# A blocked window-attention scan: the next block's first sweep is issued ahead of the convergence flag's load

## The chip, the core and the metric

The kernel runs on one core of a Trainium2 chip. The metric is the device time of one execution in microseconds (us); smaller is better. TensorE (PE) multiplies matrices into PSUM, VectorE (DVE) and ScalarE (ACT) work element by element, GpSimd (POOL) does small work on SBUF, SyncE (SP) issues DMA transfers. Each engine runs its own instruction stream; semaphores order them.

## The reference

A windowed attention with a recurrence is followed by two layer norms and a mixture of experts. The recurrence is what matters here: each new value is a softmax-weighted sum of the 64 values before it and a zero row, and enters the window of the next step.

```python
def step(buf, q_i):                      # buf: the last 64 values of each of 4 batches
    ki = jnp.concatenate([buf, jnp.zeros((B, 1, D))], axis=1)
    scores = jnp.einsum('bwd,d->bw', q_i[:, None, :] * ki, w2_w) + w2_b[0]
    alpha = jax.nn.softmax(scores, axis=1)
    v_i = jnp.einsum('bwd,bw->bd', ki, alpha)
    return jnp.concatenate([buf[:, 1:, :], v_i[:, None, :]], axis=1), v_i
_, vs = jax.lax.scan(step, init_buf, qs)
y = jnp.tanh(v_local) * feature + feature        # then layer norms, router, 8 experts, a last norm
```

There are 4 batches of 2048 steps with 256 channels.

## The kernel before

The program has four stages: a preparation up to some 97 us of the span, the scan up to some 1045 us, the routing of tokens to experts, and the experts with the last norm. The change touches the scan alone.

The scan goes over 64 blocks of 32 steps; the 4 batches of a block lie side by side on the 128 partitions. Blocks 4 to 61 are a loop of 29 rounds of two blocks each, written out for either parity `p`, with a few blocks ahead of it and behind it. Values are kept as coefficients over the first 64 rows (`R`, `Ct`). Within a block the 32 new steps depend on each other, so the block is solved by sweeps: a sweep turns the scores in `ps_na` into weights (`Ein`, an exponential on ACT, L961), scales the rows in `ps_nb` by one over the sum (`X`, DVE L1135 and L1139), and multiplies weights and rows on PE into the other pair of PSUM banks (`weigh_a`, `weigh_b`), on top of a constant part (`const_a`, `const_b`) that stems from the older blocks. A product in float32 is two passes in the profile. There are always 6 sweeps (`FIXED`); then `compare` finds the largest change of the last one, and the flag (is it over the tolerance?) goes DVE, PE (`flag_sum`, a sum over partitions), DVE (`flag_out`), memory. PE, ACT and DVE each read it into a register (`load_flag`) and branch: if it is set, a While loop does two more sweeps, compares again and reads the flag again; if not, the next block begins.

Beside the sweeps of block n the engines prepare block n + 1. PE: `prep_window` (scores of the window, 8 passes on 64 rows), `prep_shift` (turns the shifts, behind sweep 1), `prep_old0`, `prep_zero`, `prep_const_a` and `prep_const_b` in the gaps of the later sweeps. DVE takes the maximum of the window's scores (`prep_max`, L1168); POOL makes shifts of it in a chain of three (`shifts`, L400, L402, L404, which writes `Dn`), and PE's `prep_shift` waits for the last (`step_ready`). When the block is solved, `turn_coefs` (L676) and a copy (L1150) give `Ct`, `old1_scores` makes the scores against the newest block, ACT makes weights `Eold[1]` of them (L958), and DVE copies the newest rows into `R` (L1154). The first sweep of the next block is the product of these two on top of `first_const`; before the change it stands at the head of `sweeps`, behind the flag's branch. After it ACT and DVE keep its sums as `Asb` (L976, L1192), the constant part of the later sweeps.

All matmuls are issued through one helper and so stand at L505 in the profile; they are told apart by their operands:

- `bank<-init,Ct` are `values`, whose second half is the last PE work ahead of the flag's load; `bank<-Ct,sblk` is `prep_window`
- `bank<-R,Eold` is the first sweep, and again the part of sweep 1 that the newest block gives
- `bank<-Apart,cst` and `bank<-Asb,cst` are the constant parts
- `bank<-X,Ein` are the later sweeps; `bank<-R,Ein` occurs only in the While loop
- `bank<-cst,shift_b` is `prep_shift`

Every fourth block, SP stores the finished rows of four blocks (L323, 512 KB) to memory.

## Time and profile before

| | |
|---|---|
| median of 3 runs | 2156.61 us (2155.76 to 2158.57) |
| the profiled execution's own time | 2162.24 us |
| its span | 2160.4 us |
| mean granted TensorE clock | 0.872 of full speed |
| PE busy | 1724.0 us (80%) |
| DVE, POOL, ACT busy | 1060.5, 728.1, 637.6 us |
| chain that ended last | PE 73%, issue 11%, POOL 7%, DVE 5% |

The span is the time between the first and the last recorded instruction; about 2 us of the execution lie around it. Busy time of PE is modelled from pipelined matmuls, so a busy PE may run at half of its clock: the granted clock says which. Instructions that only touch registers, branch, wait for a semaphore or load the flag are not in the rows; where an engine waits on them, the idle time in brackets says "issue".

### The profile page before, as it was taken

To read this page: it belongs to the slowest core of one execution; us is meant where nothing else is said; L and a number is where in the kernel's file an instruction comes from. 1 tells how busy PE (TensorE), PEld (TensorE's weight loads), DVE (VectorE), ACT (ScalarE), POOL (GpSimd) and SP (SyncE) were. 2 spreads that over 40 slices of the span, in tenths; PEclk is the share of its full clock that TensorE was granted. 3 is DMA by queue.
4 is the path that set the end of the run, shared out by engine and by line. 5 is a ranking of instruction groups with operands and counts; after the bars stand their busy time and mean duration, and the time that the engine had idled before them with its cause. 6 is when DMAs were issued, how large, how long until landed. Compare 5 with 4: busy or idle time off the path is not lost.

```text
span 2160.4 us, 39750 instructions
## 1 busy us (share of the span) xinstructions
PE 1724.0 (80%) x11923; PEld 1446.8 (67%) x11923; DVE 1060.5 (49%) x3154; ACT 637.6 (30%) x1565; POOL 728.1 (34%) x1170
## 2 busy tenths in 40 slices
PE   5688889899898989899567999999999999991000
PEld 4576777777777777777345788788878788881000
DVE  2144444444444444444496554555454555444665
ACT  2422223222223222323201334344334443440000
POOL 1122334333333333333304231313131322106876
PEclk9888888888888888989688999999999999995555
DMA  5500000000000000000000121212122121105444
GB/s 129 145 13 10 0 10 10 10 10 10 10 10 10 10 10 10 10 0 10 20 0 29 41 82 54 79 40 82 47 79 77 51 79 50 49 20 174 127 127 125
DMA packets 81656, 100.40 MB, mean 46 GB/s; under 512 B 16985, under 2 KB 71074, under 8 KB 81442
## 3 DMA queue, kind: packets, MB, share of 16 engines
q1 hardware_dynamic: 69282, 65.75, 9.8%
q0 software_dynamic: 12288, 33.57, 5.4%
q8 instruction: 45, 0.74, 0.1%
q14 instruction: 41, 0.34, 0.1%
HBM read 65.74 MB, written 33.56 MB: 46 GB/s over the span
## 4 chain that ended last, share of the span: by engine, by line
PE 73%; issue 11%; POOL 7%; DVE 5%; ACT 2%; DMA 1%; ACTq 0%; POOLq 0%; SPq 0%; DVEq 0%
PE bank L505 71%; POOL wbuf L483 5%; DVE h_low L1374 1%; ACT h_high L1050 1%; PE bank L574 1%; PE bank L676 1%; DVE w_low L1362 1%; PE bank L847 1%; ACT arena L909 1%; POOL rstd_out L496 0%; DVE dT_high L1352 0%; DVE dT_low L1355 0%; DMA bqcol<-in_L_attn_wq_b 0%; DVE dT L1285 0%; POOL w_both L451 0%
## 5 line engine op out<-in xcount | busy, mean ns | idle before, releaser
L505 PE MATMUL bank<-w_both,h_high 128*128 128x512 f32 x1024 | 370.2, 403 | 28.9 <-DVE h_low L1374 16.8
L1055 ACT ACTIVATE arena<-bank,b1T 128x512 f32<-128x512 f32 x256 | 176.5, 689 | 547.3 <-PE bank L505 547.1
L1374 DVE TENSOR_TENSOR h_low<-arena,h_high 128x512 fp32r<-128x512 f32 x256 | 202.9, 805 | 231.3 <-ACT h_high L1050 231.2
L458 POOL DMA_INDIRECT stage<-x_rows,slot_token x128 | 138.0, 1078 | 517.0 <-PE bank L847 387.4
L505 PE MATMUL bank<-w_both,h_low 128*128 128x256 f32 x1024 | 289.4, 283 | 0.0
L961 ACT ACTIVATE Ein<-bank,col 128x128 f32<-128x128 f32 x322 | 118.2, 367 | 486.3 <-DVE col L1135 473.8
L505 PEld LDWEIGHTS bank<-w_both,h_high 128*128 128x128 f32 x1024 | 194.8, 190 | 79.0 <-DVE h_low L1374 22.1
L505 PE MATMUL bank<-X,Ein 128*128 128x132 f32 (+1 forms) x1140 | 222.0, 318 | 2.2 <-DVE X L1139 2.0
L505 PE MATMUL bank<-dT_high,w_high 128*128 128x512 f32 x512 | 200.4, 391 | 5.4 <-POOL w_both L451 3.5
L505 PE MATMUL bank<-dT_high,w_low 128*128 128x512 f32 x512 | 200.5, 392 | 0.0
L505 PE MATMUL bank<-dT_low,w_high 128*128 128x512 f32 x512 | 200.0, 391 | 0.0
L505 PEld LDWEIGHTS bank<-w_both,h_low 128*128 128x128 f32 x1024 | 196.5, 192 | 0.0
L505 PEld LDWEIGHTS bank<-X,Ein 128*128 128x128 f32 x1140 | 182.9, 223 | 10.6 <-ACT Ein L961 3.2
L1135 DVE RECIPROCAL col<-bank 128x1 f32<-128x1 f32 x384 | 64.5, 168 | 236.6 <-PE bank L505 235.1
L505 PE MATMUL bank<-R,Eold 128*128 128x132 f32 x744 | 170.9, 354 | 1.6 <-issue 1.4
L483 POOL DMA_INDIRECT wbuf<-expert_out,slot_get x128 | 132.4, 1034 | 117.0 <-DMA expert_out<-orow 78.8
L505 PE MATMUL bank<-Asb,cst 128*128 128x97 f32 (+1 forms) x940 | 168.3, 302 | 3.2 <-issue 3.2
L1050 ACT CAST h_high<-arena 128x512 fp32r<-128x512 f32 x256 | 153.2, 611 | 0.0
L505 PEld LDWEIGHTS bank<-Asb,cst 128*128 128x128 f32 x940 | 147.7, 219 | 4.7 <-issue 4.7
L505 PEld LDWEIGHTS bank<-R,Eold 128*128 128x128 f32 x744 | 141.1, 255 | 10.9 <-issue 5.9
L1384 DVE TENSOR_TENSOR orow<-bank,b_sb 128x256 f32<-128x256 f32 x128 | 53.8, 421 | 147.2 <-PE bank L505 147.2
L1139 DVE TENSOR_SCALAR X<-bank,col 128x96 f32<-128x96 f32 x316 | 100.3, 317 | 47.3 <-PE bank L505 24.2
(174 smaller groups left out, 2818.1 us busy)
## 6 DMA issues: line engine op xcount, KB each, us to landing
wbuf<-in_L_ffn_w SPq DMA_DIRECT2D x16, 1024.0 KB, 8.0
expert_out<-orow SPq DMA_DIRECT2D x32, 512.0 KB, 2.9
stage<-in_L_attn_feature SPq DMA_DIRECT2D x64, 128.0 KB, 2.5
x_rows<-xs SPq DMA_DIRECT2D x16, 512.0 KB
out<-stage SPq DMA_DIRECT2D x64, 128.0 KB, 2.6
xs<-x_rows SPq DMA_DIRECT2D x8, 512.0 KB, 9.4
stage<-x_rows,slot_token POOLq DMA_INDIRECT x128, 2.9
wbuf<-expert_out,slot_get POOLq DMA_INDIRECT x128, 2.9
```

What stands on the lines that cost most here:

```text
L458: pool.indirect_dma_start(stage[j % 2][:, t, :], None, x1d, bass.IndirectOffsetOnAxis(ap=slot_token[:, n:n + 1], axis=0), bounds_check=NT ...
L483: pool.indirect_dma_start(gat[j % NR][:, k, :], None, ffn, bass.IndirectOffsetOnAxis(ap=slot_get[:, k, j:j + 1], axis=0), bounds_check=SLO ...
L505: return pe.matmul(o, l, r, start=start, stop=stop, **kw)
L574: last = pe.transpose(ps_xt[:, kc * P:(kc + 1) * P], x1s[:, kc * P:(kc + 1) * P], ident)
L676: pe.transpose(ps_ct, R[p][:, 0:W], ident).then_inc(ct_psum, 1)
L961: act.activation(Ein[k % 2][:].rearrange("p (b i) -> p b i", b=B), ps_na[k % 2][:, 0:AB].rearrange("p (b i) -> p b i", b=B)[:, :, 0:S], AC ...
L1050: act.copy(h_high[:, m, :], h_raw[:, m, :]).then_inc(h_rounded, 1)
L1055: act.activation(h_raw[:, m, :], ps_h[m % len(ps_h)][:], ACT.Relu, bias=b1T[:, bass.ds(e, 1), m:m + 1].rearrange("p o m -> p (o m)")).then ...
L1135: v.reciprocal(rz, z_sum).then_inc(recip_done, 1)
L1139: return v.tensor_scalar(dst[:, 0:GX], ps_nb[k % 2][:, 0:GX], rz, None, ALU.mult)
L1374: v.tensor_tensor(h_low[:, m, :], h_raw[:, m, :], h_high[:, m, :].bitcast(F32), ALU.subtract).then_inc(h_ready, 1)
L1384: v.tensor_tensor(orow[s % 2][:, t, :], ps_o[t % 2][:, D:2 * D], b2_sb[:, bass.ds(u * 2 + p, 1), :].rearrange("p o d -> p (o d)"), ALU.add ...
```

## The change

The first sweep of block n + 1 leaves the head of `sweeps` and is issued at the end of block n, ahead of `load_flag`, on PE (`first_sweep`), DVE (`first_rows`) and ACT (`first_weights`). Its weights and rows go to buffers of their own (`Efirst`, `Xfirst`, views of `hot`, which the scan doesn't use), and it has semaphores of its own. `old1_scores` now stands ahead of `flag_sum`; `prep_window` of the next block stands ahead of the flag's load too, and DVE copies `Ct` ahead of the flag's last step. What would overwrite data that a repeat still needs stands behind the flag: the copies into `Asb` and `prep_max`. Where a repeat comes, the first sweep is made again at its end.

```diff
+            def first_sweep(slot, c):
+                pe.wait_ge(r1_ready, c)
+                pe.wait_ge(e1_ready, c)
+                mm(ps_na0[:, 0:AB].rearrange("p (b i) -> p b i", b=B), Eold[1][:], every(R[slot][:, W:GX + 1]), start=False).then_inc(first_a, 1)
+                mm(ps_nb0[:, 0:GX + 1], Eold[1][:], R[slot][:, 0:GX + 1], start=False).then_inc(first_b, 1)
             def sweeps(n, p, prep):
...
-                if prep:
-                    prep_window(n, 1 - p)
-                pe.wait_ge(r1_ready, c)
-                pe.wait_ge(e1_ready, c)
-                weigh_a(0, Eold[1][:], R[slot])
-                weigh_b(0, Eold[1][:], R[slot])
                 const_a(1, Apart)
                 const_b(1, Apart)
                 weigh_a(1, Eold[1][:], R[slot], False, False)
                 weigh_b(1, Eold[1][:], R[slot], False, False)
...
+                        pe.wait_ge(x_first, c)
+                        pe.wait_ge(e_first, c)
+                        weigh_a(1, Efirst[:], Xfirst)
+                        weigh_b(1, Efirst[:], Xfirst)
...
                     first_const()
+                    old1_scores(n, 1 - p, c + 1)
                 flag_sum(c)
-                if prep:
-                    old1_scores(n, 1 - p, c + 1)
-                else:
-                    hold(pe, "pe", ct_ready, c + 1)
+                if scanned(n + 2):
+                    prep_window(n + 1, p)
...
                 values(n - 1, 1 - p, 1)
+                if prep:
+                    first_sweep(p, c + 1)
                 pe.reg_mov(left, PAIRS)
                 load_flag(c)
...
+            def first_weights(c):
+                act.wait_ge(first_recip, c)
+                act.activation(Efirst[:].rearrange("p (b i) -> p b i", b=B),
+                               ps_na0[:, 0:AB].rearrange("p (b i) -> p b i", b=B)[:, :, 0:S], ACT.Exp, scale=rz_first
+                               ).then_inc(e_first, 1)
...
+            def first_rows(c):
+                v.wait_ge(first_a, c)
+                v.reciprocal(rz_first, ps_na0[:, S:S + 1]).then_inc(first_recip, 1)
+                v.wait_ge(first_recip, c)
+                v.wait_ge(first_b, c)
+                v.tensor_scalar(Xfirst[:, 0:GX], ps_nb0[:, 0:GX], rz_first, None, ALU.mult).then_inc(x_first, 1)
...
             def scan_block(n, p):
...
+                v.tensor_copy(Asb[:, AB:ALEN], ps_nb0[:, 0:GX + 1]).then_inc(b_kept, 1)
                 if prep:
-                    prep_max(n)
-                for k in range(FIXED):
+                    prep_max(n, checks(v, n, extra) + 1)
+                for k in range(1, FIXED):
...
                 compare(c, p)
+                if prep:
+                    old1_rows(p, c + 1)
                 flag_out(c)
                 if prep:
-                    old1_rows(p, c + 1)
+                    first_rows(c + 1)
                 v.reg_mov(left, PAIRS)
                 load_flag(c)
```

How the order of instructions moves is shown at two places. The first is PE at the end of a block, from the constant part of the next block's first sweep to the flag's load (`col` is the flag's column; bank2 and bank6 hold the first sweep). Before:

```order
L505 MATMUL bank6<-Apart,cst 128x97
L661 ISA
L505 MATMUL bank3<-cst,col 1x1 [waits dmax_ready]
L249 REGISTER_ALU [waits apart_ready]
L505 MATMUL bank1<-sblk1,Ct 128x128 [waits ct_ready]
L505 MATMUL bank5<-sblk1,Ct 32x32 x4
L505 MATMUL bank4<-init,Ct 32x128 x4
L658 TENSOR_LOAD flag [waits flag_ready]
```

With the change:

```order
L510 MATMUL bank6<-Apart,cst 128x97
L254 ISA [waits apart_ready]
L510 MATMUL bank1<-sblk1,Ct 128x128 [waits ct_ready]
L510 MATMUL bank5<-sblk1,Ct 32x32 x4
L510 MATMUL bank3<-cst,col 1x1 [waits dmax_ready]
L254 REGISTER_ALU
L510 MATMUL bank0<-Ct,sblk0 32x64 [waits sblk_ready]
L510 MATMUL bank0<-Ct,sblk0 32x64 x3
L510 MATMUL bank4<-init,Ct 32x128 x4
L510 MATMUL bank2<-R0,Eold1 128x132 [waits e1_ready,r1_ready]
L510 MATMUL bank6<-R0,Eold1 128x97
L663 TENSOR_LOAD flag [waits flag_ready]
```

`old1_scores` has moved ahead of `flag_sum`, and `prep_window` and the first sweep have come in ahead of the load, which now stands behind the wait for `e1_ready` and `r1_ready`.

The second is DVE at the head of the next block, from its first instructions behind the flag's load. Before:

```order
L1168 TENSOR_REDUCE col<-bank0 128x1 [waits win_scored]
L1184 REGISTER_ALU
L1135 RECIPROCAL col<-bank2 128x1 [waits a_psum]
L1136 REGISTER_ALU
L1186 REGISTER_ALU [waits recip_done]
L1139 TENSOR_SCALAR X0<-bank6,col 128x96 [waits b_psum]
L1192 COPY Asb<-bank6 128x97
L1126 TENSOR_SCALAR tn<-y,mv,rstd 128x256 [waits z_done,ln_rs0]
```

With the change:

```order
L1210 COPY Asb<-bank6 128x97
L1485 ISA
L1198 TENSOR_REDUCE col<-bank0 128x1 [waits win_scored]
L1215 REGISTER_ALU
L1158 RECIPROCAL col<-bank3 128x1 [waits a_psum]
L1159 REGISTER_ALU
L1217 REGISTER_ALU [waits recip_done]
L1162 TENSOR_SCALAR X1<-bank7,col 128x96 [waits b_psum]
L1149 TENSOR_SCALAR tn<-y,mv,rstd 128x256 [waits z_done,ln_rs0]
```

Before, the maximum for `shifts` comes first and the copy into `Asb` last; now the copy comes first, and the maximum behind it. The reciprocal and the scaling of the first sweep are gone from here: they stand ahead of the flag's load, and the pair shown is that of sweep 1. `norm_y` (`tn<-y`) comes a sweep later.

## Rows read from the trace of the kernel before

**Rows 1.** The page: PE's busy time, and the granted clock in 40 slices.

```profile
PE 1724.0 (80%) x11923; PEld 1446.8 (67%) x11923; DVE 1060.5 (49%) x3154; ACT 637.6 (30%) x1565; POOL 728.1 (34%) x1170
...
PEclk9888888888888888989688999999999999995555
```

**Rows 2.** PE's instructions on `Ct`: what ended the idle time before them (us, times).

```profile
  issue: 62.5, 60
```

**Rows 3.** Windows from flag to flag: length, then busy time by engine; PEclk last but two.

```profile
423.60:436.01 12.41, 11.37 (x120) 9.48 (x123) 6.88 (x28) 4.32 (x16) 5.53 (x13) 1.00 0.00 0
436.01:450.48 14.47, 13.01 (x119) 11.13 (x123) 6.55 (x28) 4.31 (x16) 5.53 (x13) 0.88 0.02 7
450.48:466.38 15.90, 14.25 (x119) 12.09 (x123) 6.50 (x28) 4.32 (x16) 5.68 (x13) 0.79 0.08 27
...
480.81:494.87 14.06, 13.02 (x119) 11.14 (x123) 6.47 (x28) 4.32 (x16) 5.63 (x13) 0.88 0.00 0
494.87:510.65 15.78, 14.34 (x119) 12.17 (x123) 6.55 (x28) 4.31 (x16) 5.62 (x13) 0.78 0.02 6
510.65:525.31 14.66, 13.02 (x119) 11.10 (x123) 6.47 (x28) 4.32 (x16) 5.53 (x13) 0.88 0.08 29
```

**Rows 4.** Timeline of a block's start at full clock: start, duration, engine, instruction [idle before].

```profile
423.53 0.42 PE L505 MATMUL bank<-init,Ct 64*32 64x128 f32 x8
423.67 0.19 DVE L1154 COPY R<-bank 128x32 f32<-128x32 f32 x1 [0.50 <-PE bank L505]
...
424.64 0.32 PE L505 MATMUL bank<-Ct,sblk 64*32 64x64 f32 x8 [0.68 <-issue]
...
424.95 0.66 PE L505 MATMUL bank<-R,Eold 128*128 128x132 f32 x4
425.01 0.22 DVE L1168 TENSOR_REDUCE col<-bank 128x1 f32<-128x64 f32 x1 [1.15 <-PE bank L505]
...
425.45 0.61 PE L505 MATMUL bank<-Apart,cst 128*128 128x132 f32 x4
425.45 0.17 DVE L1135 RECIPROCAL col<-bank 128x1 f32<-128x1 f32 x1 [0.22 <-PE bank L505]
...
425.75 0.32 DVE L1139 TENSOR_SCALAR X<-bank,col 128x96 f32<-128x96 f32 x1
...
425.98 0.25 DVE L1192 COPY Asb<-bank 128x97 f32<-128x97 f32 x1
...
426.50 0.38 POOL L404 TENSOR_SCALAR Dn<-cst,shift_b 128x32 f32<-128x32 f32 x1 [0.20 <-POOL shift_b L402]
...
427.33 0.38 PE L505 MATMUL bank<-cst,shift_b 128*4 128x128 f32 x2
```

**Rows 5.** Timeline of a block's start at half clock, four blocks later.

```profile
482.89 1.07 PE L505 MATMUL bank<-Apart,cst 128*128 128x132 f32 x4
...
483.71 0.47 POOL L404 TENSOR_SCALAR Dn<-cst,shift_b 128x32 f32<-128x32 f32 x1 [0.20 <-POOL shift_b L402]
...
486.19 0.38 PE L505 MATMUL bank<-cst,shift_b 128*4 128x128 f32 x2
```

**Rows 6.** Timeline around the flag in a block where SP stores rows.

```profile
509.44 0.36 SPq L323 DMA_DIRECT2D x_rows<-xs  x1
...
512.28 0.32 PE L505 MATMUL bank<-Ct,sblk 64*32 64x64 f32 x8 [1.29 <-issue]
```

**Rows 7.** Timeline of PE behind the flag where the loop goes round.

```profile
526.74 0.44 PE L505 MATMUL bank<-Ct,sblk 64*32 64x64 f32 x8 [1.09 <-issue]
```

**Rows 8.** Timeline of DVE across the flag where a repeat follows.

```profile
142.63 0.19 DVE L1154 COPY R<-bank 128x32 f32<-128x32 f32 x1 [0.50 <-PE bank L505]
...
143.51 0.32 DVE L1139 TENSOR_SCALAR R<-bank,col 128x96 f32<-128x96 f32 x1 [0.68 <-DVE R L1154]
```

**Rows 9.** What waited for POOL's L404 (`Dn`), in all of the scan (us, times).

```profile
  PE bank L505: 1.3, 1
```

**Rows 10.** PE's groups by form in the scan: the While loop's own product, two passes each.

```profile
L505 PE MATMUL bank<-R,Ein 128*128 128x132 f32 x12 | 3.2, 348 | 0.2
```

102 lines of the change are left out of this document (57 added, 45 removed).

## The prediction

> **What bounds the kernel now.** I read the page first: PE is busy for 80% of the span, and the granted clock is near 9 tenths through the scan and lower at the end alone [rows 1]. The scan is thus a PE stage that sometimes runs at half clock. Next I asked what PE waits for in it. Ahead of `prep_window`, the first matmul behind the flag, 62.5 us in 60 waits end in nothing but "issue" [rows 2]: that is the flag's way into a register and the branch, 1.04 us in a block. Nothing of DVE, ACT or POOL stands between the flag and the next matmul, and behind it PE has no wait for the first sweep's own results.
>
> Then I cut the scan into blocks from flag to flag [rows 3]. The reader is to see three kinds: 12.41 us at full clock throughout; 14.06 to 14.66 us at 0.88; 15.78 and 15.90 us at 0.78. Of eight consecutive blocks one is of the first kind, five of the second (two not shown, of 14.43 and 14.36 us) and two of the third; they add up to 116.07 us, 14.51 us a block. A fall to half clock costs 14.06 - 12.41 = 1.65 us, and where it lasts longer 15.78 - 14.47 = 1.3 us more. The clock falls after the stop at the flag, and the longest low stretches belong to blocks in which PE stood still again soon.
>
> The stop itself has three sizes: 0.68 us [rows 4], 1.09 us where the loop goes round [rows 7], and 1.29 us in every fourth block, where SP's store of finished rows was issued just before [rows 6]. Two of four blocks go round, so the mean is (0.68 + 1.09 + 1.29 + 1.09) / 4 = 1.04 us.
>
> **The change, part by part.**
>
> *What is moved ahead of the flag on PE.* Two pieces, `prep_window` (0.32 us) and the first sweep (0.66 us) [rows 4], leave the place behind the load and stand ahead of it. PE's work stays the same, so nothing is saved by the move alone; only what PE stands still can shrink. The load now stands behind the first sweep's wait for `R`, which DVE copies at 423.67 for 0.19 us, while `values` starts at 423.53 [rows 4]: the load is issued some 0.5 us later than before. From the first matmul of the last piece ahead of the flag to the first behind it, it took 424.64 - 423.53 = 1.11 us with 0.42 us of work in it [rows 4]. With the first sweep as last piece I take the same 1.11 us with 0.66 us in it. The stop would shrink by 0.24 us if the load overlaps as well as it does with `values`, and not at all if it is held back. I take 0.15 us, for 61 blocks: **-9 us** (0 to -15).
>
> *The store's transfer.* It adds 1.29 - 0.68 = 0.61 us to each fourth stop. A load that starts 0.5 us later meets a shorter rest of the transfer. Between none and all of that I take half, 0.3 us in 15 blocks: **-4 us** (0 to -9).
>
> *The order flag, scores, `Ct`.* `old1_scores` changes place with `flag_sum`, and the copy of `Ct` with the flag's last DVE step. PE is at work through this, and the flag has 0.5 us to spare, since the first sweep waits longer for `R`. Nothing; if the cover went, each side is one instruction of DVE (0.15 us).
>
> *The first sweep's results.* Before, its reciprocal and scaling (425.45 and 425.75) run while PE does the constant part and the old part of sweep 1 [rows 4]; PE waits for neither. They move ahead of the flag, and PE still waits for neither. No gain.
>
> *What is moved behind the flag.* DVE now does the scaling of the first sweep, reads the flag, copies `Asb`, and only then takes the maximum that starts POOL's chain to `Dn`, for which PE's `prep_shift` waits. I count from M, the start of the first sweep on PE. Scaling starts at M + 0.80 (425.75 - 424.95) [rows 4]. From a DVE instruction ahead of the flag to the next one behind it: at least 0.88 us (143.51 - 142.63, into the loop) [rows 8], at most 1.34 us (425.01 - 423.67, where DVE also waited for PE) [rows 4]. I take 1.0 us, near the lower end, because the upper holds a wait of another kind. The Trainium skill, "DMA: Bandwidth & Descriptors", section "Latency and other measured facts", puts a floor of about 600 ns under such a register load; an estimate by that page alone would let DVE go on 0.4 us earlier. The row is longer than the floor, and the sum goes by the row. The copy (0.25 us, 425.98) follows: maximum at M + 2.05. From the maximum to the end of `Dn` it is 426.88 - 425.01 = 1.87 us [rows 4], and some 0.1 us until PE goes on: **`prep_shift` can start at M + 4.0** (M + 3.8 to M + 4.35).
>
> PE's side: the constant part starts at M + 1.11, and from there to `prep_shift` it is 427.33 - 425.45 = 1.88 us at full clock [rows 4] and 486.19 - 482.89 = 3.30 us at half clock [rows 5]. So PE arrives **at M + 3.0 or at M + 4.4**. Before, `Dn` was there 427.33 - 426.88 = 0.45 us early at full clock [rows 4] and 486.19 - 484.18 = 2.0 us early at half clock [rows 5], and PE waited for it once in the scan [rows 9]. Now a block that starts at full clock waits 1.0 us (0.8 to 1.35), one at half clock from the start not at all (0.05 to 0.6 us to spare), and one whose clock falls on the way something between. Behind the waiting `prep_shift` stand sweep 2 and all the rest of the block; nothing fills the wait.
>
> *What the new wait does to the clock.* A second stop, two microseconds after the first, falls where the low stretch begins or has begun. Where the rows show PE standing still again early in a low stretch, the stretch is the long one (0.78, 15.78 and 15.90 us) [rows 3]. And the one kind of block that kept its clock now gets the full wait. So I take, of eight blocks, none without a low stretch and four each with one and with the long one, against one, five and two. That is 1.65 + 2 x 1.3 = 4.25 us in eight blocks, 0.53 us a block: **+32 us** for 61. The waits themselves: half of the blocks, 0.6 us on average, 0.3 us a block: **+18 us** (half to one and a half of it).
>
> *Repeats.* The loop's product has 12 passes, so 6 repeats [rows 10]. Each makes `prep_window` and the first sweep again, 0.32 + 0.66 us less what overlaps, and less two constant products: 0.5 us, **+3 us**.
>
> **Sum:** -9 - 4 + 32 + 18 + 3 = +40 us. The profiled execution took 2162.24 us for a span of 2160.4, 5.6 us above the median of 2156.61; its blocks are like each other, so I put the difference on the median: **2197 us**.
>
> **The rivals.**
>
> *The margin holds.* If DVE gets to the maximum half a microsecond earlier than I think, at M + 1.5, `Dn` is there at M + 3.5, and most blocks, which are at half clock for some of the way, don't wait. Against it: the 0.88 us of [rows 8] is already the shortest turn that is shown, and the copy stands in front. For it: most blocks here do start at half clock. Then the shorter stops are left: -9 - 4 + 3 = -10 us, 2147 us.
>
> *The clock stays up.* If a stop of 0.68 - 0.24 = 0.44 us no longer brings the clock down, one block in four loses its low stretch: 15 x 1.65 = 25 us more, 2122 us. The Trainium skill, "TensorE: Matmul & The Clock Gate", section "Loop structure matters more than you think", says that matmuls that follow each other at once keep the clock up. The rows are of two minds: a stop of the same 0.68 us was followed by a block at 1.00 and by one at 0.88 [rows 3, 4].
>
> *A draw.* The wait occurs only in the blocks that had kept their clock, one in eight: 8 x (1.0 + 1.65) = 21 us, less 10 us: 2168 us; with half a wait there and no fall 8 x 0.5 - 10 = -6 us, 2151 us. The middle of this is no change that can be told: a measurement here tells 0.2%, 4.3 us.
>
> *The change doesn't do what it says.* The load could still be issued first or the sweep be held until after it. In the order shown for PE the sweep stands ahead of the load, so I give this nothing of its own.
>
> **How the numbers follow.** The forecast, a new wait at `prep_shift` with longer low stretches, gets 0.70; the margin holds 0.13; the clock stays up 0.07; a draw 0.10, split between no change (0.07) and a little slower (0.03). Slower by over 0.2%: 0.73; within 0.2%: 0.07; faster: 0.20. The forecast's own range is 16 + 9 - 13 + 3 = +15 us (half of the longer stretches and of the waits) to 32 + 27 + 3 = +62 us (waits of one and a half, nothing saved), 2172 to 2219 us. To leave out no more than 2 in 10 I let the range reach down to the first rival: 2145 to 2219 us.
>
> **What would show it.** In the changed profile: the stop ahead of the constant part is 0.45 to 0.65 us in a plain block and under 1.2 us in a store block; `prep_shift`'s matmuls are preceded by an idle time that POOL's `Dn` ends, in a third to two thirds of the blocks, 0.2 to 1.0 us each, where there was one; the maximum starts 2.0 us behind the first sweep; blocks from flag to flag at 0.78 become as many as those at 0.88, and none is at 1.00. The forecast is wrong if `Dn` ends ahead of PE's arrival in most blocks, if PE stands still there but the granted clock of the scan doesn't fall, or if another wait, such as that for `Asb`, comes up in front of it.

## The result and the profile after the change

The changed kernel takes **2096.4 us** (median, 2092.06 to 2101.76, 4 runs) against 2156.19 us (2153.69 to 2158.57): 0.9724 of the time, with a 95% interval of 0.9698 to 0.9750. It is **faster by 2.8%, 60 us**, where the forecast was 41 us slower. The profiled execution took 2101.76 us for a span of 2099.9 us.

The page of the changed kernel, PE's busy time and the granted clock in 40 slices (the scan ends in slice 18 or 19):

```profile
PE 1636.2 (78%) x11971; PEld 1366.3 (65%) x11971; DVE 1053.4 (50%) x3167; ACT 647.4 (31%) x1571; POOL 738.4 (35%) x1170
...
PEclk9876999999999899998598999999999999995555
```

Against [rows 1] PE has 88 us less busy time with 48 instructions more, and the nines of the clock begin in the fifth slice. Windows of the same kernel: two neighbouring blocks from flag to flag, the whole scan, a stretch in which every kernel of this text is in the scan (250 to 900 us), and the first part of the scan, where the repeats are. The columns are length, busy time and count of PE, PEld, DVE, ACT and POOL, then PEclk.

```profile
467.55:480.91 13.36, 11.14 (x115) 9.36 (x116) 6.56 (x29) 4.51 (x16) 5.83 (x13) 1.00 0.00 0
480.91:494.00 13.09, 11.15 (x115) 9.37 (x115) 6.40 (x28) 4.37 (x15) 5.75 (x13) 1.00 0.11 38
...
95.00:975.00 880.00, 749.38 (x7349) 629.12 (x7350) 412.98 (x1790) 282.22 (x947) 347.87 (x790) 0.95 0.04 14
250.00:900.00 650.00, 551.46 (x5618) 463.87 (x5617) 316.33 (x1368) 216.68 (x732) 281.39 (x637) 0.99 0.03 10
100.00:260.00 160.00, 141.00 (x1138) 117.80 (x1139) 64.27 (x283) 41.14 (x134) 37.85 (x90) 0.78 0.08 28
```

Blocks take 13.36 and 13.09 us at a granted clock of 1.00 throughout; of the kinds of [rows 3] only the first, one block in eight, had 1.00, and it took 12.41 us. So a block at full clock has become longer, and nearly every block has full clock. The same three stretches in before (its scan ends later, so the first one is longer):

```profile
95.00:1035.00 940.00, 839.22 (x7302) 710.92 (x7302) 415.77 (x1779) 272.14 (x941) 338.94 (x791) 0.86 0.04 13
250.00:900.00 650.00, 588.12 (x5163) 499.70 (x5165) 295.79 (x1259) 193.86 (x674) 251.24 (x585) 0.87 0.03 9
100.00:260.00 160.00, 138.41 (x1131) 115.85 (x1131) 64.49 (x282) 39.61 (x134) 40.19 (x95) 0.84 0.08 27
```

With the two levels 1.2 and 2.4 GHz a mean of 0.86 over 940 us is 263 us at the lower one, a mean of 0.95 over 880 us is 88 us. Half the work is done in that time, so the 175 us that are gone are worth some **88 us**, an estimate from means of two digits; PE's busy time in the scan goes from 839 to 749 us. Note the last window: up to some 260 us, where the repeats are, this trace of the changed kernel has *less* clock (0.78 against 0.84 in before), and its ninth flag is written 9.7 us later (213.38 against 203.70 us); what it wins, it wins behind that. The first part differs between traces of one and the same order of work, though: stop_longer, below, has 0.87 there and writes its ninth flag at 205.44 us.

The timeline of one block's start in the changed kernel (start, duration, engine, instruction, idle time before it and what ended that), to be read beside [rows 4]; the last row is the next block's stop:

```profile
466.19 0.40 PE L510 MATMUL bank<-init,Ct 64*32 64x128 f32 x8
466.29 0.13 DVE L1189 CAST flag<-bank 1x1 int32<-1x1 f32 x1
...
466.52 0.69 PE L510 MATMUL bank<-R,Eold 128*128 128x132 f32 x4
...
467.32 0.32 DVE L1184 TENSOR_SCALAR hot<-bank,col 128x96 f32<-128x96 f32 x1
467.55 0.68 PE L510 MATMUL bank<-Apart,cst 128*128 128x132 f32 x4 [0.34 <-issue]
...
468.24 0.26 DVE L1210 COPY Asb<-bank 128x97 f32<-128x97 f32 x1 [0.60 <-issue]
...
468.50 0.22 DVE L1198 TENSOR_REDUCE col<-bank 128x1 f32<-128x64 f32 x1
...
468.95 0.31 POOL L405 TENSOR_SCALAR col<-col,w2b_sb 128x1 f32<-128x1 f32 x1 [3.78 <-DVE col L1198]
468.96 0.61 PE L510 MATMUL bank<-Asb,cst 128*128 128x132 f32 x4
...
469.47 0.47 POOL L407 TENSOR_SCALAR shift_b<-mask_b,col 128x5 f32<-128x5 f32 x1 [0.21 <-POOL col L405]
...
470.15 0.38 POOL L409 TENSOR_SCALAR Dn<-cst,shift_b 128x32 f32<-128x32 f32 x1 [0.20 <-POOL shift_b L407]
...
470.67 0.38 PE L510 MATMUL bank<-cst,shift_b 128*4 128x128 f32 x2 [1.09 <-POOL Dn L409]
...
480.91 0.68 PE L510 MATMUL bank<-Apart,cst 128*128 128x132 f32 x4 [0.76 <-issue]
```

The stop has shrunk to 0.34 us in a plain block and 0.76 us where the loop goes round; in a store block it is 0.76 us too. PE's new wait at `prep_shift` is there. What waited for `Dn` in the whole scan of the changed kernel (us, times), where [rows 9] had one wait of 1.3 us:

```profile
who waited for it (us, times):
  PE bank L510: 56.4, 55
```

So the wait that was forecast came, in 55 of 62 places, three times the total that was forecast, and the kernel is faster all the same, because the clock hardly falls any more. The experiments ask why it does not.

### The profile page after: what moved, and what is told of

Read it like the earlier page. It is cut to its first block, busy times and chain, and to the rows that moved or that the text cites. A ratio compares the mean times of both kernels' runs of the same rounds, so it can differ in the third digit from the quotient of the medians.

```text
span 2099.9 us, 39879 instructions
## 1 busy us (share of the span) xinstructions
PE 1636.2 (78%) x11971; PEld 1366.3 (65%) x11971; DVE 1053.4 (50%) x3167; ACT 647.4 (31%) x1571; POOL 738.4 (35%) x1170
## 4 chain that ended last, share of the span: by engine, by line
PE 65%; issue 13%; POOL 10%; DVE 7%; ACT 2%; DVEq 2%; DMA 1%; ACTq 0%; POOLq 0%; SPq 0%
PE bank L510 62%; POOL wbuf L488 5%; ACT h_high L1072 1%; DVE h_low L1408 1%; POOL shift_b L407 1%; POOL Dn L409 1%; PE bank L579 1%; PE bank L681 1%; DVEq L1193 1%; POOL col L405 1%; DVE w_low L1396 1%; PE bank L860 1%; ACT arena L922 1%; DVE col L1198 1%; DVE Asb L1210 1%
## 5 line engine op out<-in xcount | busy, mean ns | idle before, releaser
L1408 DVE TENSOR_TENSOR h_low<-arena,h_high 128x512 fp32r<-128x512 f32 x256 | 198.0, 785 | 233.9 <-ACT h_high L1072 233.7
L974 ACT ACTIVATE Ein<-bank,col 128x128 f32<-128x128 f32 x260 | 95.7, 368 | 301.4 <-DVE col L1158 297.4
L510 PE MATMUL bank<-X,Ein 128*128 128x132 f32 (+1 forms) x892 | 158.4, 293 | 2.8 <-DVE X L1162 1.8
L510 PE MATMUL bank<-Asb,cst 128*128 128x97 f32 (+1 forms) x916 | 153.0, 285 | 1.6 <-issue 1.6
L510 PE MATMUL bank<-R,Eold 128*128 128x132 f32 (+1 forms) x768 | 142.9, 297 | 0.1
L1158 DVE RECIPROCAL col<-bank 128x1 f32<-128x1 f32 x322 | 54.1, 168 | 163.5 <-PE bank L510 160.4
L510 PEld LDWEIGHTS bank<-Asb,cst 128*128 128x128 f32 x916 | 130.6, 200 | 2.4 <-issue 2.4
L510 PEld LDWEIGHTS bank<-X,Ein 128*128 128x128 f32 x892 | 123.7, 194 | 11.2 <-ACT Ein L974 4.3
L405 POOL TENSOR_SCALAR col<-col,w2b_sb 128x1 f32<-128x1 f32 x62 | 19.2, 310 | 302.7 <-DVE col L1198 302.7
L510 PEld LDWEIGHTS bank<-R,Eold 128*128 128x128 f32 x768 | 113.7, 203 | 13.8 <-DVE R L1177 12.8
```

Source lines behind the costliest of these rows:

```text
L405: pool.tensor_scalar(mxb, mx, 0.0, w2b_sb[:], ALU.max, ALU.add).then_inc(win_maxb, 1)
L510: return pe.matmul(o, l, r, start=start, stop=stop, **kw)
L974: act.activation(Ein[k % 2][:].rearrange("p (b i) -> p b i", b=B), ps_na[k % 2][:, 0:AB].rearrange("p (b i) -> p b i", b=B)[:, :, 0:S], AC ...
L1158: v.reciprocal(rz, z_sum).then_inc(recip_done, 1)
L1408: v.tensor_tensor(h_low[:, m, :], h_raw[:, m, :], h_high[:, m, :].bitcast(F32), ALU.subtract).then_inc(h_ready, 1)
```

## The experiments

The theories, as the expectations name them. T1: full-array products next to the stop keep the clock up, small ones on both sides bring it down. T2: the shorter stop alone keeps it up. T3: the new wait at the shift does, by the block's new rhythm. Three more came up on the way: T4, more work in each block, wherever it stands; T5, the work and idle time of the whole block; T6, the whole stretch of small products and stop around the flag, T1 without the condition on the columns used.

Every run changes the order or the work around the flag. The table has all of them: the median time, its ratio to before, the granted clock between 250 and 900 us, how often the trace's clock record falls to the lower level in that stretch, and the stop of a plain block, of one where the loop goes round and of a store block. (The expectations count falls over a slightly longer stretch, in which before has 44 instead of 38.)

| kernel | us | ratio (95%) | clock | falls | stops, us |
|---|---|---|---|---|---|
| before | 2156 | 1 | 0.87 | 38 | 0.68, 1.08, 1.29 |
| changed | 2096.4 | 0.9698 to 0.9750 | 0.99 | 1 | 0.34, 0.76, 0.76 |
| full_beside_stop | 2067.8 | 0.9566 to 0.9609 | 1.00 | 1 | under 0.15, 0.45, 0.63 |
| thin_beside_stop | 2069.6 | 0.9580 to 0.9623 | 1.00 | 1 | under 0.15, 0.57, 0.74 |
| thin_one | 2093.1 | 0.9669 to 0.9723 | 0.95 | 16 | 0.33, 0.73, 0.94 |
| thin_behind | 2117.4 | 0.9798 to 0.9836 | 0.95 | 14 | 0.54, 0.93, 1.15 |
| thin_mid | 2166.1 | 1.0016 to 1.0052 | 0.90 | 25 | 0.68, 1.08, 1.29 |
| tiled_beside_stop | 2160.5 | 0.9991 to 1.0031 | 0.88 | 34 | 0.62, 1.04, 1.15 |
| const_ahead_before | 2091.6 | 0.9679 to 0.9712 | 0.95 | 15 | 0.21, 0.65, 0.86 |
| const_last | 2111.6 | 0.9760 to 0.9828 | 0.90 | 26 | 0.22, 0.62, 0.83 |
| sweep_behind_flag | 2141.7 | 0.9891 to 0.9958 | 0.98 | 3 | 0.49, 0.49, 0.98 |
| window_behind_flag | 2092.8 | 0.9674 to 0.9735 | 0.97 | 12 | 0.55, 0.95, 0.98 |
| both_behind_flag | 2237.7 | 1.0322 to 1.0396 | 0.83 | 21 | 0.5 to 1.2 |
| wait_in_stop | 2084.9 | 0.9640 to 0.9677 | 1.00 | 1 | 0.56, 0.98, 0.94 |
| stop_longer | 2090.5 | 0.9659 to 0.9700 | 0.99 | 1 | 0.34, 0.76, 0.76 |
| max_ahead | 2068.2 | 0.9577 to 0.9612 | 1.00 | 0 | 0.34, 0.76, 0.76 |
| max_and_const_ahead | 2074.9 | 0.9606 to 0.9662 | 1.00 | 0 | under 0.15, 0.49, 0.50 |
| w2b_ahead | 2038.5 | 0.9413 to 0.9455 | 1.00 | 0 | 0.34, 0.76, 0.76 |
| w2b_and_const_ahead | 2021.3 | 0.9350 to 0.9381 | 1.00 | 0 | under 0.15, 0.49, 0.50 |

### Work put into the stop of the kernel before

```diff
 # full_beside_stop, in scan_block of the kernel before
                 values(n - 1, 1 - p, 1)
+                for _ in range(2 if prep else 0):
+                    mm(ps_na0[:, 256:256 + P], ident, const("mask_in"), False, False)
                 pe.reg_mov(left, PAIRS)
 # thin_beside_stop: the same with
+                    mm(ps_na0[0:1, 256:256 + P], one, const("mask_in"), False, False)
```

> The kernel before, with two products of 128 columns added behind the second half of the values, the last work ahead of the flag's load: identity (128x128) as stationary operand, into 128 unused columns of the first sweep's bank. They are about 0.43 us of work a block and use the whole array. Three theories of why the changed kernel is 60 us faster while it waits at the shift in every block. T1, what stands next to the stop: small products (one column, 32 columns) on both sides of it bring the clock down, full-array ones keep it up: expects the granted clock to stay at 1.0 through most of the scan, blocks of 12.6 to 13.0 us instead of 14.5, total 2040 to 2090 us. T2, the shorter stop alone: expects the same here, since the added work lies in the stop and shortens it. T3, the new wait at the shift (another rhythm of the block) keeps the clock up: expects no change of the clock and 0 to 27 us more, 2156 to 2185 us.

> The same two products of 128 columns at the same place, but with a stationary operand of one column, so that one column of the array is used; time taken and length of the stop should be those of the run with the full array. T1 (what stands next to the stop): the clock still falls in nearly every block, 2150 to 2185 us. T2 (the shorter stop alone): the same as with the full array, clock up, 2040 to 2090 us. T3 (the wait at the shift): no change of the clock, 2156 to 2185 us.

Both gave the same time, 2068 and 2070 us: **useless work in the stop makes the kernel before faster by 4%**, more than the change does. T1 in its first form, that full-array products are needed, fell: one column of the array does as well. So did T3, since these kernels have no wait at the shift. The timeline of thin_beside_stop around the flag where the loop goes round, and its stretch of 250 to 900 us:

```profile
439.57 0.42 PE L505 MATMUL bank<-init,Ct 64*32 64x128 f32 x8
439.93 0.60 PE L505 MATMUL bank<-cst 128*1 128x128 f32 x4
441.09 0.32 PE L505 MATMUL bank<-Ct,sblk 64*32 64x64 f32 x8 [0.57 <-issue]
```

```profile
250.00:900.00 650.00, 606.00 (x6004) 496.74 (x6002) 350.90 (x1415) 218.12 (x759) 279.64 (x658) 1.00 0.03 10
```

The added products stand where PE stood still, the stop is 0.57 instead of 1.08 us, and the clock is 1.00. Up to here the shorter stop (T2) explains everything. The next four test it: half the work in the stop, the same work directly behind the load, the same work in mid-block, and work of another shape.

```diff
 # thin_one: one product instead of two
+                if prep:
+                    mm(ps_na0[0:1, 256:256 + P], one, const("mask_in"), False, False)
 # thin_behind: at the head of sweeps, behind the load
+                for _ in range(2):
+                    mm(ps_na0[0:1, 256:256 + P], one, const("mask_in"), False, False)
                 if prep:
                     prep_window(n, 1 - p)
 # thin_mid: in sweep 3, behind prep_old0
+                    if k == 2:
+                        for _ in range(2):
+                            mm(ps_nb1[0:1, 256:256 + P], one, const("mask_in"), False, False)
 # tiled_beside_stop: ahead of the load, shaped like the values
+                for b in range(B if prep else 0):
+                    mm(ps_na0[S * b:S * (b + 1), 256:256 + P],
+                       Ct[0:W, 1 - p, S * b:S * (b + 1)], init[:, b, 0:P], False, False)
```

> The kernel before with one product of 128 columns and a one-column stationary operand at the end of the work ahead of the flag's load, where two of them brought 2156 us to 2070. The stops should be 0.5, 0.9 and 1.1 us, between those of before (0.68, 1.09, 1.29) and those with two (about 0.1, 0.6, 0.7). If it is the length of the stop: a part of the falls stays, 2080 to 2135 us. If any work at the end keeps the clock up: 2060 to 2075 us. If it takes the whole of two: 2150 to 2170 us.

> The kernel before with the same two products of the one-column operand directly behind the flag's load, ahead of the window's products: the same added work, next to the stop, but the stop keeps its length. T2 (the length of the stop): the clock falls as often as before, 2156 us plus up to 27 us of added work, 2150 to 2190 us. T4 (more work in each block, wherever it stands, keeps the clock up): 2065 to 2100 us.

> The kernel before with the same two one-column products in the middle of the block (behind the scores with the oldest rows, in the third sweep), where TensorE has hardly any idle time at the full clock. The stops at the flag stay exactly 0.68, 1.09 and 1.29 us. T2 (the stop): the clock falls in nearly every block, 2156 us plus up to 27, 2156 to 2190 us. T4 (more work in each block, wherever it stands): the clock falls clearly less often, 2080 to 2125 us.

> The kernel before, with four products of 128 columns made like the values (64 rows by 32 columns of the array each, the four side by side) behind the values, ahead of the flag's load. They take the array about as long as the two one-column products did (0.42 us) and fill the stop by as much. T6, the stretch around the flag in which no product with a 128-row operand and an output of its own over the array runs alone (values, stop and window's products together) brings the clock down: the four added products lengthen that stretch's small work and leave its length as it is, so the clock falls in most blocks, 30 of 51 or more, 2130 to 2190 us. T2, the stop's length alone: as with the one-column products, 2 or 3 falls, 2062 to 2080 us.

thin_one came out between, as T2 had it (2093 us, 16 falls). thin_behind fell into neither range (2117 us, 14 falls): the added products start sooner behind the load than the window's products did, perhaps because they need no semaphore, and the stop got 0.15 us shorter without being meant to. thin_mid is slower by 0.2 to 0.5%, inside T2's range, but with 25 falls instead of 38 at stops that did not change at all: its clock of 0.90 won back most of the 26 us of added work. That is a first mark against the stop's length alone. tiled_beside_stop kept 34 falls, as its T6 had it, but it is weaker evidence than was planned, as its timeline shows:

```profile
457.01 0.64 PE L505 MATMUL bank<-init,Ct 64*32 64x128 f32 x16
458.79 0.32 PE L505 MATMUL bank<-Ct,sblk 64*32 64x64 f32 x8 [1.14 <-issue]
```

Sixteen such passes take 0.64 us where eight took 0.42, so only 0.2 us was added, and the stop of that store block is still 1.14 us. The load is issued a little ahead of the end of PE's queued work, and further ahead over long passes than over these short ones; short ones moved the load instead of filling the stop.

### The change, undone in parts

```diff
 # sweep_behind_flag, in scan_block of the changed kernel (in the While loop likewise)
-                if prep:
-                    first_sweep(p, c + 1)
                 pe.reg_mov(left, PAIRS)
                 load_flag(c)
+                if prep:
+                    first_sweep(p, c + 1)
 # window_behind_flag: prep_window leaves next_start and heads sweeps
-                if scanned(n + 2):
-                    prep_window(n + 1, p)
 ...
+                if prep:
+                    prep_window(n, 1 - p)
                 const_a(1, Apart)
 # both_behind_flag: behind each load_flag, window first
                 load_flag(c)
+                if scanned(n + 2):
+                    prep_window(n + 1, p)
+                if prep:
+                    first_sweep(p, c + 1)
```

> The changed kernel (2096 us) with one part undone: the first sweep is issued behind the flag's load again, in both places, with its own buffers; the window's products stay ahead of the flag. The stop is 0.68 us again, with the values (32 rows of the array) ahead of it and full-array products behind it. T1 (what stands next to the stop): one side of the stop is still full, so the clock falls in a part of the blocks, 2110 to 2170 us. T2 (the length of the stop): the clock falls in nearly every block as before, 2140 to 2190 us. T3 (the wait at the shift keeps it up): the wait gets 0.3 us shorter but stays, the clock stays at 1.0, 2096 to 2120 us.

> The changed kernel with the other part undone: the four small products of the window's scores stand behind the flag's load again, directly behind the stop; the first sweep stays ahead of the load, so the stop stays at 0.34 us. The window's chain then starts about 0.5 us later, so the wait at the shift grows from 1.2 to 1.5 or 1.8 us a block: plus 20 to 40 us by itself. T1 (what stands next to the stop): one side of the stop is small again, the clock falls in a part of the blocks, 2130 to 2190 us, mean granted clock of the scan well below that of the changed kernel. T2 (length of the stop) and T3 (the wait): the clock stays at 1.0, 2110 to 2140 us.

> The changed kernel with both parts undone: the window's products and then the first sweep stand behind the flag's load again, in the order of the kernel before; the sweep's own buffers and the order of the copies stay as changed. With one part undone there were 4 falls of the clock (sweep behind, 2142 us) and 14 (window behind, 2093 us). If the clock is kept up by the full-array passes that the change put between the small products and the stop, either part alone holds most of it, and with both undone the falls come back: 35 or more, 2175 to 2230 us (2142 plus 30 falls of 1.65 us). If it is kept up by something else in the change (the own buffers, the order of the copies, the wait at the shift): under 15 falls, 2130 to 2160 us.

With the sweep behind the flag the time goes up by 45 us, inside T1's and T2's ranges, but not for their reason: the clock stays at 0.98 with 3 falls. ACT's and DVE's reads of the flag now stand behind the sweep's results, the block at full clock becomes 13.4 to 13.9 us long, and PE's waits for `Dn` grow from 56 to 68 us. With the window behind the flag there are 12 falls and yet the time is that of the changed kernel (2092.8 us), below every range given: the wait for `Dn` shrinks to 18 us in 31 blocks, because PE, held longer in the stop, arrives later. **With both undone the clock is down again, and the kernel is slower than before by 3.6%**, 8 us over the range given, though with fewer falls than the 35 that were expected. Its timeline around one flag, and its stretch of 250 to 900 us:

```profile
506.94 0.42 PE L510 MATMUL bank<-init,Ct 64*32 64x128 f32 x8
508.11 0.32 PE L510 MATMUL bank<-Ct,sblk 64*32 64x64 f32 x8 [0.74 <-DVE flag L1191]
508.35 0.69 PE L510 MATMUL bank<-R,Eold 128*128 128x132 f32 x4
...
512.90 0.38 PE L510 MATMUL bank<-cst,shift_b 128*4 128x128 f32 x2 [1.32 <-POOL Dn L409]
```

```profile
250.00:900.00 650.00, 565.12 (x4818) 474.32 (x4817) 272.22 (x1172) 185.24 (x624) 232.56 (x538) 0.83 0.02 8
```

Here is what the forecast described: the stop, and 1.3 us of waiting at `prep_shift` in the same block, and a clock of 0.83, lower than in before. There are fewer falls than in before, 21 against 38, and each lasts longer: (1 - 0.83) x 2 x 650 = 221 us at the lower level, 10.5 us a fall, against 169 us and 4.4 us. The order around the flag is thus what carries the clock; the sweep's own buffers and the order of the copies, which this kernel keeps, do not.

### The stop made longer, and shorter, without added work

```diff
 # stop_longer, in sweeps of the changed kernel
+                for _ in range(8):
+                    pe.reg_mov(left, PAIRS)
                 const_a(1, Apart)
 # wait_in_stop: the waits for the first sweep's results come first
+                pe.wait_ge(x_first, c)
+                pe.wait_ge(e_first, c)
                 const_a(1, Apart)
 ...
-                        pe.wait_ge(x_first, c)
-                        pe.wait_ge(e_first, c)
                         weigh_a(1, Efirst[:], Xfirst)
```

> The changed kernel (2096 us) with eight register moves (about 0.3 to 0.5 us) of TensorE's sequencer behind the flag's load, ahead of the first constants: no work of the array is added or moved, the stops of 0.34, 0.76 and 0.76 us become about 0.7, 1.1 and 1.1, and the 1.2 us wait at the shift gets shorter by as much, so that the path of the block stays as it is. T2 (the length of the stop sets the clock): the clock falls again in a third to nearly all of the blocks, 2120 to 2165 us. If the clock is kept up by what stands next to the stop (T1) or by the wait at the shift (T3): 2094 to 2106 us.

> The changed kernel (2096 us) with TensorE's waits for the first sweep's results (first weights and first rows) ahead of the second sweep's constants instead of behind them. No work is added or moved on the array. The stop at the flag grows to about 1.0 us in every block (the results come 1.6 to 1.8 us behind the start of the load; the first constants stood at 0.86 or 1.28), and the 1.2 us wait at the shift shrinks by as much, so that the path of the block and TensorE's idle time in a block stay the same: idle time is taken from the shift and put into the stop. T2 (the length of the stop): falls come back in a third to nearly all of the blocks, 2115 to 2165 us. T5 (the idle time of the whole block, or the work in it, sets the clock): as the changed kernel, 2088 to 2104 us.

stop_longer tells nothing on the stop: no such move appears in its trace and the stops are those of the changed kernel, so it is a second measurement of that one (2090.5 us). wait_in_stop did what it was made for:

```profile
462.57 0.69 PE L510 MATMUL bank<-R,Eold 128*128 128x132 f32 x4
463.82 0.66 PE L510 MATMUL bank<-Apart,cst 128*128 128x132 f32 x4 [0.56 <-DVE hot L1184]
...
466.58 0.38 PE L510 MATMUL bank<-cst,shift_b 128*4 128x128 f32 x2 [0.76 <-POOL Dn L409]
```

```profile
250.00:900.00 650.00, 551.91 (x5704) 464.74 (x5704) 321.28 (x1387) 220.12 (x744) 279.52 (x643) 1.00 0.03 10
```

The stop is 0.56 us in a plain block and 0.94 to 0.98 us in the others, longer than in thin_one with its 16 falls, and the clock holds at 1.00. The closest pair is window_behind_flag, made of the same kernel, with nearly the same stops (0.55, 0.95 and 0.98 us) and 12 falls: there the window's small products follow the stop, here full ones do. **T2, the length of the stop alone, fell.** The time is 3 us below the range of T5, which had the idle time of the whole block decide; but T5 cannot hold either: over 250 to 900 us PE is busy for 552 us here at a clock of 1.00, and for 588 us in before at 0.87 and 590 us in tiled_beside_stop at 0.88. Part of those 588 us is work that takes longer at the lower clock, so compare blocks at 1.00 as well: one of before is busy for 11.37 of 12.41 us [rows 3] and the clock falls in the next, one of the changed kernel for 11.14 of 13.36 us and it holds.

```diff
 # const_ahead_before: load_flag of the kernel before
                 hold(pe, "pe", flag_ready, c)
+                if prep:
+                    const_a(1, Apart)
                 pe.reg_load(more, flag[0:1, 0:1])
 # const_last: const_a(0, Apart) leaves first_const and goes behind the values
             def first_const():
-                const_a(0, Apart)
                 const_b(0, Apart)
 ...
                 values(n - 1, 1 - p, 1)
+                if prep:
+                    const_a(0, Apart)
```

> The kernel before with one useful part alone moved into the stop: the constant part of the second sweep's weights (4 passes of 132 columns, 0.43 us) ahead of the flag's load, behind the wait for the flag. Nothing else is moved, no work is added, no new wait at the shift. The stops of 0.68, 1.09 and 1.29 us become about 0.3, 0.65 and 0.8. T2 (the length of the stop): the clock stays up as with the added products (2068 us), and without their cost: 2035 to 2060 us. T4 (only more work in a block keeps the clock up): the clock falls as before, and the time is shorter by 0.2 to 0.43 us a block at most, 2125 to 2150 us.

> The kernel before, with the weights' constants of the first sweep (4 passes of 132 columns, full array, 0.43 us) issued behind the values instead of ahead of the flag's sum: one part of the work ahead of the load changes places, nothing is added, nothing is moved past the flag. TensorE's queue reads ahead further over such passes, so the stops may get 0.2 us shorter (0.45, 0.85 and 1.05 us). T6 (the stretch without full products): it is cut between the values and the stop, the clock stays up in most blocks, under 12 falls of 51, 2040 to 2085 us. T2 (the stop's length): stops as long as or longer than those of const_ahead_before, which had 19 falls and 2092 us: 2085 to 2130 us. T5 (work and idle time of the whole block): nearly unchanged, 2135 to 2160 us.

const_ahead_before, one useful product moved into the stop, gains 3% but keeps 15 falls (2092 us, where T2 had 2035 to 2060 and T4 2125 to 2150). It adds no work, so T4 cannot explain its gain. const_last came in T2's range of time, but has 26 falls at the same stops; T6 had expected under 12, and fell in this form. The full passes that const_last puts in front of the stop were taken from a place between one and two microseconds earlier, those of const_ahead_before from behind the stop. That this is why they help less was not tried by itself.

### The new wait taken away

```diff
 # max_ahead: the maximum goes ahead of the flag's load, behind flag_out
+            def max_ahead(c):
+                v.wait_ge(win_scored, c + 1)
+                v.tensor_reduce(mx, ps_win_scores, AX.X, ALU.max).then_inc(max_made, 1)
 # and at the head of the block, behind the copy of Asb
-                    prep_max(n, checks(v, n, extra) + 1)
+                    v.wait_ge(max_made, checks(v, n, extra))
+                    v.sem_inc(win_max, 1)
 # w2b_ahead: POOL's first step too, and the release ahead of the copy of Asb
+                v.wait_ge(max_made, c)
+                v.tensor_scalar(mxb, mx, 0.0, w2b_sb[:], ALU.max, ALU.add).then_inc(w2b_made, 1)
 # max_and_const_ahead, w2b_and_const_ahead: load_flag as in const_ahead_before,
 # and in the While loop one product that closes the sum it left open
```

> The changed kernel, with the maximum of the next window's scores taken by VectorE ahead of the flag's load (in its idle stretch between writing the flag and the first sweep's reciprocal) and only released to GpSimd by a semaphore at the block's start. GpSimd's three steps start about 0.8 us earlier, so step Dn should be ready before TensorE comes to the shift. T2 (the stop at the flag sets the clock; the wait at the shift is a plain loss beside it): the 56 us of waits for Dn nearly go, the clock stays at 1.0, blocks of 12.3 to 12.7 us instead of 13.2, total 2035 to 2065 us. T3 (the wait's rhythm keeps the clock up): with the wait gone the clock falls again in most blocks, 2080 to 2150 us.

> The kernel with the maximum taken ahead of the flag, and beside it the constant part of the second sweep's weights (4 passes of 132 columns, 0.43 us a block, useful work) issued ahead of the flag's load, behind the wait for the flag. The stop shrinks by up to 0.43 us (0.34, 0.76 and 0.76 us to about 0, 0.35 and 0.35) without added work. T2: clock at 1.0, and 15 to 25 us less than with the maximum ahead alone, 2010 to 2045 us. If what follows the stop then waits for the copies on ScalarE and VectorE (the second sweep's end to the third's constants), the gain is given back there: within 5 us of the run with the maximum ahead alone.

> The kernel with the maximum ahead of the flag (2068 us), with the next step (maximum with 0, plus w2b) taken by VectorE ahead of the flag too, and the release to GpSimd ahead of VectorE's copy of the constants: GpSimd has two steps behind the flag, and Dn is ready about 0.75 us earlier, 0.0 to 0.1 us ahead of TensorE. T2: the wait for Dn (38 us in all) is gone, the clock stays up, blocks of 11.9 and 12.5 us, total 2025 to 2045 us. T3 (some wait at the shift is needed for the clock): falls come back, over 2068 us. If another chain (the copies of the constants, the second sweep's weights) is as late as Dn: 2050 to 2066 us.

> As the run before it, and the constant part of the second sweep's weights ahead of the flag's load as well (with the maximum alone ahead that gave nothing, 2075 us against 2068, because the wait for Dn grew from 38 to 59 us). With Dn early, the shorter stop should now show: 10 to 25 us less than without it, 2005 to 2030 us. If TensorE then waits for Dn again, or for the copies: within 5 us of the run without it.

max_ahead came in just above T2's range: 28 us less, where that range asked for 31 to 61. The release stood behind the copy of `Asb` there, and the waits only went from 56.4 to 38.3 us. max_and_const_ahead gave back what the shorter stop won, and 6.6 us more: PE came to `prep_shift` sooner and waited 58.6 us. With POOL's first step ahead as well, the waits are gone. What waited for `Dn` in w2b_ahead, and its chain in one block:

```profile
who waited for it (us, times):
  PE bank L512: 1.3, 1
```

```profile
459.66 0.23 DVE L1204 TENSOR_REDUCE col<-bank 128x1 f32<-128x64 f32 x1
...
459.92 0.21 DVE L1206 TENSOR_SCALAR col<-col,w2b_sb 128x1 f32<-128x1 f32 x1
...
462.33 0.32 POOL L409 TENSOR_SCALAR shift_b<-mask_b,col 128x5 f32<-128x5 f32 x1 [3.94 <-DVEq L1220]
...
462.85 0.37 POOL L411 TENSOR_SCALAR Dn<-cst,shift_b 128x32 f32<-128x32 f32 x1 [0.20 <-POOL shift_b L409]
...
463.36 0.27 PE L512 MATMUL bank<-cst,shift_b 128*4 128x128 f32 x1
```

`Dn` ends at 463.22 and PE's product at 463.36 has no idle time before it. The clock stays at 1.00 without any wait at the shift, so T3 is out, and 2038.5 us is inside T2's range. w2b_and_const_ahead, the **best version, takes 2021.3 us, 6.2 to 6.5% less than before**. Its stop where the loop goes round is 0.49 us in place of 0.76:

```profile
446.63 0.42 PE L512 MATMUL bank<-Apart,cst 128*128 128x132 f32 x2
...
447.54 0.46 PE L512 MATMUL bank<-Apart,cst 128*128 128x97 f32 x2 [0.49 <-issue]
```

The 17 us that this wins over w2b_ahead are mostly not the shorter stop, block by block. In the two traces 13 us of it are there by 264 us (the fourteenth flag is written at 263.75 and at 251.03 us), where the repeats are and the clock is 0.94 against 0.83 between 100 and 260 us; from there to the last flag it is 3 us in 54 flags. Why the first part gains so much was not tried.

## Why the prediction was wrong

**The step that failed** is "What the new wait does to the clock", the term of +32 us: that the clock goes on falling after each stop and that the second stop makes the low stretches longer. The clock all but stopped falling (38 falls and one between 250 and 900 us), which the prediction had named as a sign that it is wrong: PE stands still at `prep_shift`, and the granted clock doesn't fall. From the means over the scan, 0.86 and 0.95, the term is some -88 us in place of +32. What the prediction built on, that a long low stretch is one in which PE stood still again early, is not in the trace of before either. This is PE in the long block that starts at 450.48 us [rows 3]:

```profile
452.12 0.44 PE L505 MATMUL bank<-Ct,sblk 64*32 64x64 f32 x8 [1.29 <-issue]
...
457.69 1.07 PE L505 MATMUL bank<-X,Ein 128*128 128x132 f32 x4
458.59 0.61 PE L505 MATMUL bank<-Asb,cst 128*128 128x132 f32 x4
...
460.95 0.46 PE L505 MATMUL bank<-zrow,zexp 4*128 4x132 f32 x2 [0.23 <-issue]
```

Between the stop and 460.95 us no idle time of PE is listed, and by 458.59 the passes are fast again; in the other long block, from 494.87 us, the next idle time listed ends at 505.22 us. The prediction had priced a fall from the rows (1.65 us) and had not asked what PE did ahead of it. In [rows 4] the stop lies between the values and the window's products, both made of four small products side by side; the change puts the first sweep in front of the stop, and the constants follow behind it. both_behind_flag restores that neighbourhood inside the changed kernel, and the falls return.

What the runs show of that neighbourhood, and what they don't: with small products on both sides of the stop there are 21 to 38 falls (before, thin_mid, tiled_beside_stop, both_behind_flag); with other products on both sides, one or none (the changed kernel, wait_in_stop, max_ahead, w2b_ahead); with two products added ahead of the load, one (full_beside_stop and thin_beside_stop); with one added there (thin_one), with two behind the load (thin_behind), or with a full product ahead of the load and the window's products still behind the stop (const_ahead_before, window_behind_flag), 12 to 16. Not the length of the stop (wait_in_stop), not the wait at the shift (w2b_ahead), not the columns of the array that a product uses (thin_beside_stop), and not the busy time (552 us at 1.00, 588 us at 0.87) orders the runs by itself. const_last, with 26 falls, and sweep_behind_flag, with 3 in spite of the values ahead of its stop, say that what stands a microsecond further off counts as well. A rule that orders all of the runs is **left open**.

The other steps, in their order:

- *The stop at the flag and the store's transfer* (-9 and -4 us): right in kind, too small. The mean stop between 250 and 900 us went from 1.04 to 0.64 us, some -24 us for 61 blocks, where -13 was taken. The first sweep hides 0.34 us of a plain stop, where 0.15 was taken, and 0.53 us of the store's, where 0.15 + 0.3 was.
- *The order flag, scores, `Ct`; the first sweep's results* (0): no new wait shows at either.
- *What is moved behind the flag*: right. The maximum was put at M + 2.05, and is at 468.50 - 466.52 = 1.98; `prep_shift` at M + 4.0, and is at 4.15; PE's arrival at full clock at M + 3.0, and PE's work ahead ends at 469.57, M + 3.05. Between two instructions of DVE across the flag there are 468.24 - 467.32 = 0.92 us; 1.0 was taken. Of these 0.32 us are the scaling itself, and DVE stands still for 0.60 us; the load's own record runs from 467.54 to 467.85, with the branch and register work behind it. The floor of about 600 ns that the Trainium skill gives in "DMA: Bandwidth & Descriptors", section "Latency and other measured facts", agrees with that idle time of 0.60 us, though the load's own record is half as long; the prediction set it against a span that holds an instruction as well, and so called the row longer than the floor.
- *The waits* (+18 us): mis-sized, 56.4 us. A block at full clock waits 0.5 to 1.2 us, 1.0 us on average, as worked out; but half of the blocks were to have arrived late, at half clock, and only seven do, six of them in the first 250 us. Those seven wait for nothing, as the prediction had it. The failed step on the clock is behind this one too.
- *Repeats* (+3 us): not measured alone. In the trace of the changed kernel the first part of the scan is the one place that looks like the forecast: a clock of 0.78 against 0.84 between 100 and 260 us, and 9.7 us lost by the ninth flag. With 0.87 and 1.7 us in stop_longer, this is no steady effect of the change.

Together: -24 (stop) + 56 (wait) + 3 (repeats) - 88 (clock) = -53 us, against -60 measured. The windows say the same: in the scan PE's idle time goes from 940 - 839 = 101 to 880 - 749 = 131 us and its busy time from 839 to 749 us, +30 and -90. The rival "the clock stays up" named what came, and was given 0.07 and 2122 us; its reason, a plain stop of 0.44 us, is the one that wait_in_stop refutes. It was also too small: it let one block in four keep its clock, because it tied the fall to the length of a plain stop, and it had no wait in it.

The sentence that went with it, the Trainium skill's "TensorE: Matmul & The Clock Gate", section "Loop structure matters more than you think", that matmuls which follow each other at once keep the clock up, goes with the sign of the result. As a rule it does not order the runs: wait_in_stop stands still for 0.56 and 0.76 us in the plain block shown above and keeps 1.00, while const_last, busy for 606 of 650 us (in part at the lower clock), has 0.90.

## What to carry to other kernels

Where a stop sits between small products and the granted clock is under 1 in the stage, look at the order before looking at the wait: moving a long product into the stop, or even adding two useless ones, was worth 1.1 and 1.4 us a block here (65 and 88 us), where the mean stop shrank by 0.5 and 0.7 us. Price a clock term with both signs, since a change that adds a wait of 1 us a block can still win 2.8%. And when work is moved ahead of a synchronisation, move the chain behind it too: the same change with two steps of `Dn`'s chain ahead of the flag, and one product more in the stop, took 2021 us instead of 2096.

## What the runs showed of the hardware that was not expected

- Two products of 128 columns with a stationary operand of one column kept the clock up as two with 128 columns did: 1.00 and 1.00, one fall each.
- Low stretches can be longer where falls are fewer: some 4.4 us a fall in before, some 10.5 us in both_behind_flag, the kernel with the stop and the wait at the shift. It is no rule: thin_one, with 16 falls and a clock of 0.95, comes to 4.1 us a fall.
- How far ahead of the end of PE's work the flag's load is issued depends on that work: 0.35 us ahead over the values, 0.52 us over the first sweep, 0.78 us where a constant product followed the sweep. Passes of 128 columns or more hide the load; sixteen small ones in 0.64 us hid next to nothing.
- POOL's L407 took 0.47 us in the block of the changed kernel shown above, beside VectorE's L1149 (469.50, 0.41 us), and 0.33 us in that of wait_in_stop, where VectorE's L1162 ran beside the most of it. `Dn` is ready that much sooner, which may be why wait_in_stop is 6 to 11 us faster than the changed kernel (2090.5 and 2096.4 us in its two measurements); it was not tried.
